# A graph attention layer on eight cores: the early part reordered, group work moved into the loop, another head split at the end

### Which function is being tuned?

```python
h_prime = (x @ weight.T).reshape(n, heads, f_out)          # n 8192, 4 heads of 32 features
alpha_src = jnp.sum(h_prime * att_src, axis=-1)
alpha_dst = jnp.sum(h_prime * att_dst, axis=-1)
C = alpha_src[None, :, :] + alpha_dst[:, None, :]
tau = adj_t * jnp.exp(jnp.maximum(0.2 * C, C))
att_weights = tau / jnp.sum(tau, axis=1, keepdims=True)
z = jnp.einsum('mnh,nhf->mhf', adj_t * att_weights, h_prime)
y = layernorm(x + z.reshape(n, heads * f_out) + bias)
```

### What does the change do?

TensorE's early list does all rough sums (`s0` to `s7`) before the projections of chunks 1 to 7 and lets the spreading of the maxima follow projection 2. ScalarE's and the vector engine's lists become shorter: the comparisons, the source terms, the weights and the pieces (2 and 3) of chunk 1 and of later groups move into the loops over tiles, by two tables (`ACT_AT`, `DVE_AT`) that name what follows which tile; the two mask steps of tile 3 are done in the loop too. The denominators' columns are split off from `weights` as a step of their own (`denominators`, "v"), and the wait for the weights moves to `multiply`. In tiles 54 to 61 ScalarE takes 2, 3, 2, 3, 2, 3, 2, 3 heads in place of 2, 3, 3, 2, 3, 2, 3, 3.

```diff
-PE_ORDER = "p0 d0 d1 d2 d3 s0 s1 s2 s3 s4 p1 s5 s6 s7 p2 p3 t p4 b p5 p6 p7".split()
-ACT_ORDER = "E p0 d0 d1 d2 d3 c0 p1 c1 p2 c2 p3 e0 p4 p5 e1 h0 p6 h1 p7 q e2 h2 e3 c3 h3".split()
-DVE_ORDER = ("l0 l1 l2 t0 l3 f0 f1 l4 f2 f3 l5 l6 c0 l7 c1 c2 a n0 f4 n1 k0 k1 b t1 f5 g f6 t2 w0 r1 m0 m1 w1 r2 m2 x0 t3 r3 x1 x2 "
-             "w2 c3 m3 n2 w3 n3 k2 k3 x3 f7").split()
+PE_ORDER = "p0 d0 d1 d2 d3 s0 s1 s2 s3 s4 s5 s6 s7 p1 t p2 b p3 p4 p5 p6 p7".split()
+ACT_ORDER = "E p0 d0 d1 d2 d3 c0 p1 c1 p2 e0 p3 c2 p4 e1 h0 p5 h1 p6 p7 c3".split()
+DVE_ORDER = "l0 l1 l2 t0 l3 f0 f1 l4 f2 f3 l5 l6 l7 c0 a c1 f4 b t1 f5 g n0 k0 w0 v0 m0 m1 r1 n1 k1 w1 v1 x0 x1 c2 n2 k2 c3".split()
+ACT_AT = {4: "h2", 5: "q e2", 6: "h3", 17: "e3"}
+DVE_AT = {4: "m2", 5: "x2 t2 r2", 6: "m3", 7: "x3", 8: "w2", 10: "v2", 15: "t3", 17: "r3", 19: "w3", 26: "v3"}
 ROW_HEADS = (3, 2, 1, 0)
-EARLY_ROUNDS = 4
 ACT_HEADS = (3, 2, 3, 2, 3, 3, 2, 3)
 FIRST_HEADS = (2, 2, 1, 2, 2, 2, 2, 2)
+LAST_HEADS = (2, 3) * 5
...
             if i >= NT - HALVED:
                 return 2
+            if i >= NT - len(LAST_HEADS):
+                return LAST_HEADS[i - NT + len(LAST_HEADS)]
...
             for i in range(EARLY_STEPS, STEPS):
                 compare(i)
+                for what in ACT_AT.get(i, "").split():
+                    step(what)
                 for n in pieces_at(i - HIGH_LAG):
                     high(n)
...
             def multiply(n):
                 tiles, kind, v = piece(n)
+                dve.wait_ge(wgt_ready, group_of(tiles.start) + 1)
...
                 op.then_inc(wgt_ready, 1)
+
+            def denominators(g):
+                tiles = slice(GROUPS[g][0] * CHUNK, GROUPS[g][1] * CHUNK)
+                last = by_kind[:, :, :, tiles, :, FO]
                 for kind in range(2):
                     op = dve.tensor_scalar(last[:, 0, kind, :, :], wgt[:, kind, tiles, :], FEATURE_SCALE, None, ALU.mult)
...
             for i in range(EARLY_STEPS, STEPS):
-                if i > EARLY_ROUNDS:
-                    other_edges(i - 1)
+                other_edges(i - 1)
                 compare(i)
-                if i > EARLY_ROUNDS:
-                    keep_edges(i - 1)
+                keep_edges(i - 1)
+                for what in DVE_AT.get(i, "").split():
+                    step(what)
                 for n in pieces_at(i - LOW_LAG):
                     low(n)
```

More of the change, by code:

```diff
@@ L457, in load_table, with step @@
                 return lambda _: act.preload_act_table(func)
-            for what in ACT_ORDER:
+            def step(what):
                 {"E": load_table(ACT.Exp), "p": copy_projected, "d": copy_row,
                  "e": exponentials, "q": own_exponentials, "h": high, "c": compare}[what[0]](int(what[1:] or 0))
+            for what in ACT_ORDER:
+                step(what)
             for i in range(EARLY_STEPS, STEPS):
                 compare(i)
+                for what in ACT_AT.get(i, "").split():
+                    step(what)
                 for n in pieces_at(i - HIGH_LAG):
@@ L569, in weights @@
                 tiles = slice(GROUPS[g][0] * CHUNK, GROUPS[g][1] * CHUNK)
-                last = by_kind[:, :, :, tiles, :, FO]
                 dve.wait_ge(exps, g + 1)
@@ L586, in weights @@
                 op.then_inc(den_done, 1)
-                dve.wait_ge(wgt_ready, g + 1)
             def largest(c):
@@ L623, in references, with step @@
                 dve.wait_ge(prep, 8)
+            def step(what):
+                {"t": terms, "r": relative, "w": weights, "v": denominators, "m": multiply, "x": low, "c": compare, "k": keep_edges, "n": other_edges,
+                 "l": largest, "f": compare_last_head, "a": maxima, "b": maxima_of_all, "g": references}[what[0]](int(what[1:] or 0))
             for what in DVE_ORDER:
-                {"t": terms, "r": relative, "w": weights, "m": multiply, "x": low, "c": compare, "k": keep_edges, "n": other_edges,
-                 "l": largest, "f": compare_last_head, "a": maxima, "b": maxima_of_all, "g": references}[what[0]](int(what[1:] or 0))
+                step(what)
             EPI = 7
```

### What did one profiled run look like?

How to read it: one execution, slowest core, us unless ns; L and a number is a source line. 1 busy time by engine, 2 the same in 40 slices (tenths; PEclk the granted TensorE clock), 3 DMA queues, 4 the chain that set the end, 5 groups by cost and what they waited for, 6 DMA issues and landing times.

```text
span 251.0 us, 11681 instructions; the slowest of 8 cores (244.9 to 251.0 us)
## 1 busy us (share of the span) xinstructions
PE 211.6 (84%) x5335; PEld 204.6 (81%) x5335; DVE 226.5 (90%) x366; ACT 203.0 (81%) x229; POOL 51.2 (20%) x88
## 2 busy tenths in 40 slices
PE   0699894883999998999999998999899999999300
PEld 0648784883999998999999998999899999999200
DVE  1589999999999999999999999999999999871980
ACT  2068788795999999999999999999999999930030
POOL 1009600200121121212113321234031000021261
PEclk9999997999599999999999999999999999999955
DMA  4995999976467776666676657676666000000002
GB/s 82 273 331 37 69 79 78 94 116 51 30 47 47 53 54 44 48 48 48 46 57 48 51 47 48 47 47 54 48 46 45 7 3 5 3 5 3 3 14 70
DMA packets 13250, 14.59 MB, mean 58 GB/s; under 512 B 1552, under 2 KB 12176, under 8 KB 13200
## 3 DMA queue, kind: packets, MB, share of 16 engines
q0 software_dynamic: 9216, 8.39, 47.3%
q1 hardware_dynamic: 3696, 5.44, 7.8%
q10 hardware_dynamic: 288, 0.00, 0.1%
HBM read 38.47 MB, written 0.52 MB: 155 GB/s over the span
## 4 chain that ended last, share of the span: by engine, by line
PE 69%; DVE 13%; DMA 8%; issue 5%; SPq 2%; POOL 0%; POOLq 0%; DVEq 0%
PE ps L375 38%; PE ps L385 18%; PE ps L382 13%; DMA feat<-in_xT 5%; DMA adj<-in_adj 3%; DVE val L545 2%; SPq L248 2%; DVE masks L539 1%; DVE feat L552 1%; DVE feat L583 1%; DVE stats L676 1%; DVE masks L501 1%; DVE feat L579 1%; DVE hs L660 1%; DVE d_rows L637 1%
## 5 line engine op out<-in xcount | busy, mean ns | idle before, releaser
L375 PE MATMUL ps<-feat,masks 128*128 128x66 f16 x3072 | 180.8, 195 | 10.3 <-issue 6.4
L422 ACT ACTIVATE masks<-d_rows,s_all 128x1024 fp8e4<-128x1024 f32 (+1 forms) x165 | 170.4, 1152 | 0.1
L375 PEld LDWEIGHTS ps<-feat,masks 128*128 128x128 fp8e4 x3072 | 141.2, 99 | 12.4 <-issue 12.1
L385 PE MATMUL ps<-feat,adj 128*128 128x99 f16 x1024 | 132.1, 211 | 2.1 <-issue 2.1
L382 PE MATMUL ps<-feat,masks 128*128 128x66 f16 x1024 | 117.0, 195 | 0.7 <-issue 0.7
L539 DVE TENSOR_TENSOR masks<-masks,adj 128x1024 uint32<-128x1024 uint32 (+1 forms) x66 | 80.9, 1228 | 0.8 <-ACT masks L422 0.8
L501 DVE TENSOR_SCALAR masks<-d_rows,s_all 128x1024 fp8e4<-128x1024 f32 (+1 forms) x99 | 72.3, 766 | 0.2 <-ACT d_rows L443 0.2
L282 POOL DMA_DIRECT2D adj<-in_adj x64 | 41.9, 659 | 146.8 <-PE ps L385 129.8
L382 PEld LDWEIGHTS ps<-feat,masks 128*128 128x128 fp8e4 x1024 | 67.8, 99 | 1.0 <-issue 0.9
L385 PEld LDWEIGHTS ps<-feat,adj 128*128 128x128 fp8e4 x1024 | 66.2, 98 | 1.6 <-issue 1.6
L529 DVE SCALAR_TENSOR_TENSOR masks<-masks,adj 128x256 uint32<-128x256 uint32 (+1 forms) x66 | 30.1, 456 | 0.3 <-DMA adj<-in_adj 0.3
(11 more groups left out here) (66 smaller groups left out, 51.0 us busy)
## 6 DMA issues: line engine op xcount, KB each, us to landing
adj<-in_adj POOLq DMA_DIRECT2D x64, 128.0 KB, 4.4
feat<-in_xT SPq DMA_DIRECT2D x8, 512.0 KB, 11.1
xb<-in_x_own SPq DMA_DIRECT2D x1, 512.0 KB, 7.0
out_rows<-hs SPq DMA_DIRECT2D x1, 256.0 KB, 2.5
out_rows<-hs SPq DMA_DIRECT2D x2, 128.0 KB, 1.9
w_nat<-in_w_nat SPq DMA_DIRECT2D x1, 64.0 KB, 2.3
w_ext<-in_w_t SPq DMA_DIRECT2D x1, 64.0 KB, 3.2
bias_rows<-in_bias SPq DMA_DIRECT2D x1, 64.0 KB, 11.1
```

Source lines behind the costliest of these rows:

```text
L375: pe.matmul(ps[:, t, h * HALF:(h + 1) * HALF], masks[:, slot, h, nodes], feat[:, jt, h, level * HALF:(level + 1) * HALF], start=jt == 0 an ...
L385: mm = pe.matmul(ps[:, t, ALONE:SHARED], adj8[:, jt % ADJ_RING, nodes], by_level[:, jt, level, 1, 0:OWN, :], start=False, stop=jt == NT - ...
L422: op = act.activation(masks[:, tile % RING, h, nodes], d_rows[:, h, nodes], ACT.Relu, bias=s_all[:, tile, h:h + 1], saturate=False)
```

### How fast was the old version?

| what | us |
|---|---|
| median of 3 runs | 254.2 (253.86 to 254.73) |
| the profiled execution, its own time | 252.76 |
| its span, slowest core | 251.0 |
| spans of the eight cores | 251.0, 245.8, 249.5, 244.9, 250.6, 246.8, 245.9, 250.5 |
| granted TensorE clock of the cores | 0.955 to 0.965 |
| busy on the slowest core: TensorE, vector engine, ScalarE, GpSimd | 211.6, 226.5, 203.0, 51.2 |

### Did it help?

The kernel now needs 1.1% less time.

| | before | changed |
|---|---|---|
| median of 5 executions, us | 254.2 (253.54 to 254.73) | 251.35 (249.74 to 252.36) |
| ratio of the times, 95% interval | | 0.9887 (0.984 to 0.9934) |
| span of the profiled execution, slowest core, us | 251.0 | 249.6 |
| spans of its eight cores, us | 244.9 to 251.0, mean 248.1 | 245.3 to 249.6, mean 247.5 |
| mask of tile 54 stands, mean of the cores, us | 200.3 | 201.5 |

The profiled executions are 1.4 us apart on their slowest cores, the medians 2.85 us: the profiled execution of the kernel before took 252.76 us, less than its median.

The account below looks back on a forecast made before the run. The never-idle vector engine was taken as the limit, with TensorE 5.6 us behind it on the slowest core. TensorE 3 us earlier on slow cores gave 254.2 - 3.0 = 251.2 us, range 248.4 to 254.2.

Parts of the forecast that it names:

- the 3 us of the forecast: On the slow cores, TensorE was to be 3 us earlier, which gave 254.2 - 3.0 = 251.2 us.
- some 5 us of that are to be had: At tile 54 on the slowest core, at most about 5 us of TensorE's 5.6 us lag could be gained.
- TensorE may start when the low parts of the first two pieces stand, at 42.3 us: Before the loop, TensorE's products could start once these low parts ended, read as 39.95 + 2.35 = 42.3 us.
- 3.9 us of vector work: Ahead of the first low parts, the vector engine sheds three comparisons, one multiply and small terms: 3.9 us.
- ScalarE's last copies: Before the products, ScalarE's last projected copies were estimated to end about 40 us, so TensorE starts some 2.5 us earlier.
- That start makes TensorE 3 us earlier at the end: On the slow cores, TensorE's start some 2.5 us earlier and a shorter queue were to make it 3 us earlier.
- The moved work comes back in the loop: In the loop before tile 26, the moved vector work returns, with no shift of tile 54's mask.
- The idle time and the slow clock between 60 and 70 us: From 60 to 70 us, TensorE's 2.4 us idle and clock 0.66 may stay in part.
- The other side: Early, the vector engine waits for the maxima's spread or exponentials and TensorE's clock drops again: 256 us; slower 0.14.

### Why the number was right and one of its reasons was not

The forecast was 251.2 us and the measured time 251.35. That they agree so closely is in part luck: the 3 us of the forecast were to come from TensorE's earlier start, and that start did not bring them. Step by step (a hole is an idle time of TensorE without a releaser; the lag is the time by which TensorE begins tile 54 after that tile's mask stands):

- *On the slowest core TensorE runs 5.6 us behind the vector engine at tile 54, and some 5 us of that are to be had; the quickest core has about 1 us.* Right. By the starts of the products the lag was 5.2 us on the slowest core, 3.1 in the mean and 1.1 on the quickest; changed it is 1.4 in the mean, and three cores are at zero. This is why the slowest core gained and the quickest did not (244.9 to 245.3 us).
- *TensorE may start when the low parts of the first two pieces stand, at 42.3 us.* Misread: the row of two that ends at 42.3 holds those of the second and the third piece. The first two stood at 41.2 us, and TensorE began at 41.4.
- *3.9 us of vector work leave the path to the first low parts, and TensorE starts 2.5 us earlier, held by ScalarE's last copies, which end about 40 us.* The differences are right: 3.8 us, and 40.6 to 38.0 us in the mean, with a wait of 1.3 us for ScalarE's copies. The copies ended earlier than was put down, since the products began at 37.1 to 39.5 us.
- *That start makes TensorE 3 us earlier at the end.* This is the step that failed. By tile 4 the 2.6 us had shrunk to 0.5 (54.6 to 54.1 us): the holes at products 128 and 256 grew from 0.6 and 0.3 us to 1.6 and 2.5. With the adjacency loads issued one by one both were gone, so in the changed kernel they are waits for TensorE's instructions behind the burst of adjacency loads. With TensorE held back by 4.5 us and all else as changed, most of the holes went, and tile 8 began as early (68.4 against 68.8 us).
- *The moved work comes back in the loop without a shift of tile 54's mask.* Missed: that mask stands 1.2 us later (200.3 to 201.5 us) with the same work in it. On core 3, from start to start of the vector instructions up to there, the copies of source terms take 0.8 us more, the comparisons 0.6 and the low parts 0.4. This raises the limit that the quick cores sit on.
- *The idle time and the slow clock between 60 and 70 us may stay in part.* Too little was made of it: from tile 4 to tile 8 TensorE took 16.4 us before and 14.7 changed (12.6 on a second chip, on which both kernels ran again and before took 16.4). Up to tile 8 the kernel before, with or without the features of tiles 8 to 15 moved into the loop, and the changed kernel with them put back had 6.3 to 7.3 us at the slow clock in the mean; the changed kernel had 4.3 and 3.4. In the traces a tile takes 4.88 us at 1.2 GHz and 2.76 at 2.4, so that 3 us fewer of it are 1.3 us. In the kernel before, TensorE is idle for 3.7 us on the slowest core between the last projection and the start of the products, and the clock fell to 0.5 at 41.0 us, right at that start; in the changed kernel it fell on no core before 49 us. The rest is a shorter hole at product 384 (3.6 and 4.0 us before, 2.9 and 1.2 changed).
- *The other side: waits of the vector engine around the maxima.* They did not come, since the rough sums were early; with TensorE's old order they did (1.9 and 1.2 us), and the mask of tile 54 moved by 3.1 us.

The main cause: the slowest core is one on which TensorE, not the masks, is late, and the change brings TensorE to tile 8 some 2 to 4 us earlier (71.0 to 68.8 us, and 71.0 to 67.0 on the second chip). The sum closes. On every core of both kernels the span is the end of tile 54's mask plus the lag plus 44.7 us. Between tile 8 and tile 54 the holes cost the same in both (in the mean of the cores 5.1 and 6.3 us before, 5.2 and 5.6 changed); TensorE begins tile 54 0.6 and 2.5 us earlier in the mean, which is what it gained by tile 8 less 1.5 and 2.2 us in which it now waits for masks. As the mask itself stands later, the mean lag goes from 3.1 to 1.4 us and from 4.6 to 0.7. Which core is the slowest is left to the holes: of the changed kernel's two slowest, one was at tile 8 only at 72.1 us, after a hole of 5.4 us; another was there at 67.4 us and lost 9.9 us in holes behind it.

The gain takes two parts together. With the features of tiles 8 to 15 put back alone, the start kept, the kernel took 253.3 us and TensorE was at tile 8 at 70.0 us; with these features moved alone, on the kernel before, it took 255.2 us beside 254.2, with tile 8 at 71.1 us; both together took 250.4 us beside 254.3. The split of heads in tiles 54 to 61 is worth nothing that the traces of the changed kernel show: with the old split put back every core still took the 44.7 us. The one sign the other way is in the kernel before with the features moved, where two cores without a lag took 45.4.

What stays open is the path from the moved features to the shorter hole at product 384 and the fewer slow-clock stretches: TensorE waited for no mask of tiles 2 to 7 in either case, and that hole stayed, at 2.8 us, when the adjacency loads were issued one by one. Nor does the slow clock tell a gain from none by itself: with TensorE's old order put back it was 2.1 us, and masks 3.1 us later took the gain. Open too is whether the gain holds on every chip. On one, the kernel before took 248.8 and 250.2 us in the executions in which no core was under 0.94 of the clock, and its cores at that clock had a mean span of 245.8 us, where those of the changed kernel with the later groups put back had 246.7 and those with the late start 246.8; the changed kernel itself was not run there. For the same reason, that the later groups' place is neutral is likely and not shown.

### What carries over to other kernels?

Where two engines are level over most of a kernel, look at how far the one that ends last lags at the place behind which the other cannot hold it up any more (here tile 54), core by core: that lag, not busy time, bounds what an earlier start can give. Then count whether the start survives to there; here 2.6 us were down to 0.5 after four tiles. Idle time without a releaser that falls at a fixed count of instructions, while the DMA engines are full, is worth a pacing experiment before the work itself is reordered; here it showed what two of the holes were, though the time did not follow (252.1 us).

### What did the runs show of the hardware?

TensorE's idle times without a releaser fall at multiples of 128 products (or up to four short), on every core, though not at each multiple: up to 6 us each at the first three, up to 2 us later. At products 128 and 256 the DMA share in a hole of over 0.5 us was 0.8 to 1.3 in both kernels; the longest holes, at product 384, fell at a share of 0.3 to 1.0. Wherever one of the first three was over 0.5 us, the products went on 0.8 to 1.6 us after a 16 KB transfer on TensorE's instruction queue had ended. Issuing the adjacency loads one by one let the first of these transfers begin within 0.6 us of the first product (3.0 to 4.5 us in the two kernels), took the holes at products 128 and 256 from 1.6 and 2.5 us to 0.03 and moved tile 4 from 54.1 to 48.9 us.

The eight cores do the same work in spans that differ by 4 to 6 us. In the kernel before the mask of tile 54 stands at 199.2 to 201.6 us, and TensorE's lag behind it, to which the holes and the slow clock add, is 1.1 to 5.2 us. After a hole of 5 to 6 us the granted clock was 0.5, 1.2 GHz, for 3.4 or 6.8 us. On cores whose clock was 0.84 to 0.86 over the whole span, and the products slower, the holes between tile 8 and tile 54 were 0.6 us at most, with up to 2 us on the others.
